# Pairwise field products of a recommender: sixteen 32x32 blocks of TensorE in place of four 32x128 row tiles

### What is the reference?

```
F, E = 40, 32                       # 40 fields, embeddings of 32; a batch of 2048
e = stack([tbl_f[ids[:, f]] for f in range(40)], axis=1)      # 2048 x 40 x 32
xi, xj = e[:, idx_i, :], e[:, idx_j, :]                       # the 780 pairs i < j
t = einsum('bpe,pef->bpf', xi, W)                             # W: 780 x 32 x 32
p = einsum('bpf,bpf->bp', t, xj)
z = layernorm(p @ dense_w + dense_b)                          # 16 wide
h = relu(concat([z, dense_ctx]) @ W_top1 + b_top1)
y = relu(h @ W_top2 + b_top2) @ W_top3
```

### Which lines change?

In a full pair each matmul of 32x128 becomes four of 32x32: one for each target field `t`, with the same 32 rows of `x_cols` as the moving operand, a quarter of the weights, and a quarter of the partitions of the same bank as output. Semaphores, order of the halves and all else stay.

```diff
                     if kind == "full":
                         r = 2 * half + i
                         rows = slice(r * EMB, (r + 1) * EMB)
-                        last = nc.tensor.matmul(t_ps[:, n % T_RING, i, :], w_sb[rows, at:at + ROW],
-                                                x_cols[rows, x_of(c, a), :], start=True, stop=True)
+
+                        for t in range(SLOTS):
+                            last = nc.tensor.matmul(t_ps[t * EMB:(t + 1) * EMB, n % T_RING, i, :],
+                                                    w_sb[rows, at + t * EMB:at + (t + 1) * EMB],
+                                                    x_cols[rows, x_of(c, a), :], start=True, stop=True)
```

### Where does the old version spend its time?

The page is one execution under the profiler, slowest core; times in us unless marked ns, Lnnn a source line. Parts: engine busy times, 40 slices in busy tenths (PEclk is TensorE's granted clock), DMA queues, the critical chain, the costliest instruction groups (busy, mean ns, idle before and its releaser), DMA issues.

```text
span 605.6 us, 11461 instructions
## 1 busy us (share of the span) xinstructions
PE 579.3 (96%) x4840; PEld 169.4 (28%) x4840; DVE 532.2 (88%) x516; ACT 300.7 (50%) x221; POOL 403.0 (67%) x421
## 2 busy tenths in 40 slices
PE   1899999999999999999999999999999999999977
PEld 0332222232223222222223222232222222232223
DVE  5999898989999988799989998799999998799961
ACT  3464899899908910299916920099920100000011
POOL 6777777777777777777777777777777777710000
PEclk9999999999999999999999999999999999999987
DMA  7495110201020010001020010000000000000000
GB/s 230 138 288 144 48 49 14 49 15 49 14 51 14 15 49 13 14 14 49 15 51 14 14 50 13 15 14 14 14 16 15 14 14 14 14 4 1 1 0 1
DMA packets 19746, 23.73 MB, mean 39 GB/s; under 512 B 8800, under 2 KB 16432, under 8 KB 19440
## 3 DMA queue, kind: packets, MB, share of 16 engines
q1 hardware_dynamic: 6224, 16.00, 8.5%
q0 software_dynamic: 13344, 6.90, 7.7%
q10 hardware_dynamic: 128, 0.11, 0.1%
HBM read 23.03 MB, written 0.07 MB: 38 GB/s over the span
## 4 chain that ended last, share of the span: by engine, by line
PE 86%; ACT 8%; DVE 4%; issue 1%; DMA 1%; SPq 0%; ACTq 0%
PE t_ps L638 32%; PE h_ps L653 28%; PE side_ps L623 11%; PE t_ps L643 6%; PE side_ps L687 4%; ACT hot L367 3%; ACT hot L370 3%; DVE hot L534 2%; PE t_ps L752 2%; PE side_ps L684 2%; DVE u L495 1%; DMA x_rows<-in_pick_tables 1%; DVE parts L524 0%; DVE x_rows L519 0%; PE t_ps L743 0%
## 5 line engine op out<-in xcount | busy, mean ns | idle before, releaser
L495 DVE TENSOR_TENSOR u<-t_ps,x_cols 128x1024 f32<-128x1024 f32 x400 | 465.3, 1214 | 47.6 <-PE t_ps L638 43.8
L279 POOL DMA_INDIRECT x_rows<-in_table,index x416 | 402.0, 966 | 128.0 <-issue 126.6
L638 PE MATMUL t_ps<-x_cols,w_sb 32*128 32x512 f32 x1440 | 225.0, 640 | 2.6 <-ACT x_cols L348 1.3
L653 PE MATMUL h_ps<-u,dw 128*16 128x512 f32 x1600 | 211.4, 595 | 0.0
L367 ACT ACTIVATE hot<-wide,iota_sb 128x2048 bf16<-128x2048 f16 x66 | 131.4, 1992 | 15.9 <-PE side_ps L623 13.9
L370 ACT ACTIVATE hot<-hot 128x2048 bf16<-128x2048 bf16 x66 | 126.1, 1911 | 2.1
L638 PEld LDWEIGHTS t_ps<-x_cols,w_sb 32*128 32x128 f32 x1440 | 69.5, 182 | 162.0 <-DVE u L495 82.1
L623 PE MATMUL side_ps<-hot,parts 128*32 128x512 bf16 x1392 | 94.6, 390 | 15.1 <-DVE hot L534 12.2
L653 PEld LDWEIGHTS h_ps<-u,dw 128*16 128x16 f32 x1600 | 37.2, 95 | 96.2 <-issue 54.8
L623 PEld LDWEIGHTS side_ps<-hot,parts 128*32 128x32 bf16 x1392 | 29.6, 97 | 103.8 <-issue 57.5
L643 PE MATMUL t_ps<-x_cols,w_sb 64*128 64x512 f32 x160 | 40.2, 618 | 0.3 <-DVE u L495 0.3
(11 more groups left out here) (47 smaller groups left out, 73.3 us busy)
## 6 DMA issues: line engine op xcount, KB each, us to landing
wide<-wide_scratch SPq DMA_DIRECT2D x14, 512.0 KB
x_rows<-in_table,index POOLq DMA_INDIRECT x416, 2.4
x_rows<-in_pick_tables SPq DMA_DIRECT2D x3, 512.0 KB, 7.4
dw<-in_dense_w SPq DMA_DIRECT2D x4, 336.0 KB
w_sb<-in_w_pairs SPq DMA_DIRECT2D x1, 1216.0 KB, 19.0
w_sb<-in_w_pairs SPq DMA_DIRECT2D x1, 960.0 KB, 15.6
w_sb<-in_w_pairs SPq DMA_DIRECT2D x1, 704.0 KB, 7.8
x_rows<-in_pick_tables SPq DMA_DIRECT2D x1, 640.0 KB, 4.2
```

What stands on the lines that cost most here:

```text
L279: pool.indirect_dma_start(x_rows[:, ring_of(c, s), n, :], None, table, bass.IndirectOffsetOnAxis(ap=index[:, j, c, n:n + 1], axis=0),).the ...
L495: nc.vector.tensor_tensor(u[:, n % U_RING], t_ps[:, n % T_RING], x_cols[:, g:g + 1, :].to_broadcast([128, 2, CB]), ALU.mult).then_inc(u_ok, 1)
L638: last = nc.tensor.matmul(t_ps[:, n % T_RING, i, :], w_sb[rows, at:at + ROW], x_cols[rows, x_of(c, a), :], start=True, stop=True)
L653: last = nc.tensor.matmul(h_ps[32 * r:32 * r + DENSE, :], dw[:, 4 * p + r, :], u[:, n % U_RING, i, :], start=p == 0, stop=p == NP - 1)
```

### What were the times without the change?

| | |
|---|---|
| time, median of 3 runs | 607.48 us (607.13 to 607.73) |
| profiled execution: time | 607.52 us |
| profiled execution: span | 605.6 us |
| busy: TensorE matmul / weight load | 579.3 us (96%) / 169.4 us (28%) |
| busy: VectorE / ScalarE / GpSimd | 532.2 us (88%) / 300.7 us (50%) / 403.0 us (67%) |
| granted TensorE clock, mean | 0.992 |
| chain that ended last | PE 86%, ACT 8%, DVE 4% |

### What did the forecast say?

The prediction took TensorE, 86% of the chain of waits, to bound the kernel, with VectorE almost in step. To 607.5 us it added 14 us for narrow loads less about 3 us hidden by VectorE: 618 us, range 595 to 655 us.

### Faster or slower?

The edit cost 1.1% of the run time.

The kernel became about 1% slower. Its first four times had a median of 613.88 us (612.11 to 615.27), the kernel before 607.31 us: ratio 1.0106, 95% interval 1.008 to 1.0133. Six more times, taken later, gave 612.77 us against 608.41 us, ratio 1.0078 (1.0064 to 1.0093). The medians differ by 6.6 and by 4.4 us; the two intervals share 4.9 to 5.7 us.

The account below looks back on a forecast made before the run.

Parts of the forecast that it names:

- the one that was predicted: Product stretches of full pairs: narrow loads going one by one make each stretch 0.08 us longer, +14 us over 180 pairs.
- TensorE and VectorE run almost in step: Whole kernel: chain of waits 86% TensorE; a longer product stretch reaches the end nearly undamped, a shorter one soon meets VectorE.
- the 1.214 us that a VectorE record lasts: Full pairs: VectorE was taken to need 1.214 us for each of the two halves of a pair.
- The blocks stream as long as the row tiles: Products of full pairs: the change leaves the columns streamed per block as they were.
- Loads one after another: Product stretch: loads at up to 0.03 us each start the sixteenth block 0.45 us late, +0.24 us, over 180 pairs +43 us.
- a third of that loss: Full pairs: 0.08 us x 180 = +14 us, of which VectorE's pace hides about 3 us.
- The 0.21 us set against the 0.45: Product stretch before the change: 0.21 us longer than the sums, taken as the present lateness, about one 128-column load of 182 ns.
- The way to the faster side: Full pairs: first load ends 0.09 us sooner, up to 16 us, VectorE passes 10 us: 597 us; chance of faster 0.30.
- the oversized one: Product stretches: loads going one by one cost 0.08 us in each of 180 full pairs, +14 us less about 3 us hidden.
- the sum of 618 us: Whole kernel: forecast time, 607.5 + 11 us; chance of slower 0.60, of no change 0.10.

### Why was the prediction right in its direction and wrong in its reasons?

**The main cause.** The change costs about 5 us, and more than half of that lies in nine of 200 pairs of groups: those in which layer 1 of the tower above, a matmul of 32x128, follows the products of two groups. As row tiles the products had the same shape. TensorE loaded layer 1's weights 0.54 us into the products and started its matmul 0.97 us after them, 0.1 us before they were done. With products of 32x32 the shapes differ, the load starts 1.08 us into the products, and such a pair takes 3.12 us for 2.89; three of the nine, where the products also wait for VectorE, lose up to 0.56 us each. The nine pairs lose 2.82 us, in two traces of the change alike; all pairs of the last three of the four chunks together lose 4.35 us. With products untouched and layer 1 alone cut into blocks of 32x32, the kernel lost most of this by the same break: ratio 1.0033 (1.002 to 1.0047), 2.3 us in the nine pairs. Three more pairs have layer 1 behind products of 64x128, another shape in both kernels; its load was late in both, and they take 3.95 us before and after. The Trainium skill, "TensorEngine Tiling (Array Packing)", section Key Properties, says that "Changing tiling mode (not just tile) drains the TensorE"; this case agrees: in stretches that don't wait for VectorE a load of another shape starts 1.04 to 1.09 us into products of two groups, one of the same shape 0.46 to 0.54 us.

**The second cause**, some 2 us, is the one that was predicted, at a sixth of its predicted size. A stretch is the products of one pair, up to the next matmul behind them. Each float32 matmul shows as two records, a first and a second pass. In stretches that wait for nothing they start like this:

| products as | one load, ns | second passes start, us | last block behind the first, us | stretch, us |
|---|---|---|---|---|
| four of 32x128 (before) | 181 | 0.533 | 0.020 | 1.071 |
| eight of 32x64 | 128 | 0.480 | 0.047 | 1.044 |
| sixteen of 32x32 (the change) | 101 | 0.453 | 0.128 | 1.097 |

The narrow load gains 0.080 us and the twelve additional blocks lose 0.108; the stretch came out 0.026 us longer. Fifty-seven of the 83 pairs with picks (one-hot lookups of the next chunk, between products and sums) became 25 ns longer, and the 24 with layer 2 of the tower 16 ns; 57 x 0.025 + 24 x 0.016 = 1.8 us. Eight blocks take most of the load's gain and little of the spacing. With eight the last three chunks came out even with the kernel before (-0.06 us), though they still lost 2.57 us at layer 1, and the whole kernel took 606.9 us against 608.41, ratio 0.9979 (0.997 to 0.9988). On the load the Trainium skill, "TensorE: Matmul & The Clock Gate", Part 2, states that its timing scales with the column count; the trace agrees in direction, not in proportion: 181, 128 and 101 ns for 128, 64 and 32 columns.

**Point by point.**

- *TensorE and VectorE run almost in step, so a longer product stretch reaches the end nearly undamped and a shorter one soon meets VectorE.* Half right. Most pairs with picks (57 of 83) passed on the whole 25 ns, and also the whole gain of 27 ns with eight blocks (2.664 us for 2.691): there TensorE alone sets the pace. The 55 pairs with nothing else between products and sums passed on neither in the median (2.264 and 2.263 us for 2.263): there VectorE mostly sets it, at about 1.13 us from the start of one half to the next. Not everywhere: 21 of the 49 such pairs in the last three chunks became 15 to 25 ns longer. The prediction took one average for both kinds, and took the 1.214 us that a VectorE record lasts for its pace.
- *The blocks stream as long as the row tiles.* Right: 226.6 us busy for 225.0 with four times the records, so sixteen blocks do run at once.
- *Loads one after another at up to 0.03 us each would make the sixteenth block 0.45 us late; a third of that loss, 0.08 us in each of 180 full pairs, 14 us less 3 hidden by VectorE.* This is the step that failed. Loads of blocks overlap, thirty-two in 0.26 us of busy time, and the last block starts 0.128 us behind the first. The 0.21 us set against the 0.45 was the load ahead of the first block, while the last of four row tiles started only 0.020 us behind the first. The price per stretch is 0.026 us, not 0.08, and it counts in about 100 pairs, not 180: some 2 us, not 11.
- *The way to the faster side: the narrow load ends about 0.09 us sooner and the blocks follow within a few nanoseconds.* The first half was right (0.08 us); the blocks follow 7 ns apart, 16 ns in the last three, and that outweighs it for sixteen blocks but not for eight.
- *What the prediction left out:* which other instructions had the products' shape. Layer 1 was in the profile of the kernel before (12.5 us of TensorE's busy time), but the prediction never named it. This missing term of 2.8 us made up for part of the oversized one; by that luck the sum of 618 us came nearer to the measured 612.8 to 613.9 us than its reasons deserved.

**What was tried against it.** The fetch of 8640 more instructions (72 packets on the instruction queue for 38) was a rival. With blocks in the first chunk alone, where DMA is busiest, the ratio was 0.9999 (0.9987 to 1.001), so it isn't needed. Making layer 1 blocks too, so that the shapes agree again, brought back only part: the last three chunks lost 2.91 us in place of 4.35, since only the first of layer 1's four blocks was loaded early and the other three start 0.19 us behind it. Why they do is open. Open too is the spread of the change's times (611.7 to 615.3 us over ten runs). The four highest have a mean granted clock of 0.992, the six lowest 0.994; a dip of the clock to 0.89 from 45 to 60 us was seen in traces of other variants, also with the first chunk untouched, but not in the two of the change, both taken at 0.994.

### What carries over to other kernels?

Before a matmul's shape is changed, list what stands before and behind it in TensorE's order: in this kernel a neighbour of the same shape had its weights loaded ahead and overlapped (0.54 us into products of 1.07 us), and one of another shape did not (1.08 us). Cutting columns of the stationary operand has two prices that pull against each other, the first load (shorter with fewer columns) and the spacing of the blocks (longer with more of them), so the best cut may lie between: here the stretch of eight blocks took 1.044 us, that of four 1.071 and that of sixteen 1.097. Split pairs by what sets their pace before multiplying a change by their number.

### What did the runs show of the hardware that was not expected?

- A load of float32 weights of 32 rows took 181 ns at 128 columns, 128 ns at 64 and 101 ns at 32, at the start of a stretch. By a line through the three, about 75 ns would not go with the columns (an estimate from these times).
- In the products blocks of 32x32 follow one another at 7 ns for the first thirteen and at 16 ns for the last three of sixteen, and blocks in the same 32 rows follow as closely as those in different rows. Behind such products it was not so for layer 1 as four blocks in the same 32 rows: the last three started 0.19 us behind the first.
- 8640 more instructions came with 34 more packets (0.56 MB) on the instruction queue. With a quarter of the additional instructions, all in the first chunk, no cost could be measured: ratio 0.9999 (0.9987 to 1.001).
